# Second mixture-of-experts layer: POOL makes each column of row indices just ahead of its scatter, with no bound and no limit on scatters in flight; a weight load and the gate steps stand earlier

## The chip, the cores and the metric

The kernel runs on one core of one Trainium2 chip. The metric is the device time in microseconds (us) of one execution. Before the change three executions took 1654.24, 1641.04 and 1637.95 us; their median is 1641.04 us. The execution that the profiler recorded took 1636.4 us.

## The reference, cut to what matters

Four blocks in turn, each added to its own input: an RWKV time-mix, a mixture-of-experts layer (MoE), a retention attention, and the same MoE with the same weights again. There are 4096 tokens of width 256; the MoE has 64 experts of hidden width 64, and each token goes to 4 of them, beside two shared experts.

```
x = x + attn_a(layernorm(x)); x = x + ffn(layernorm(x))
x = x + attn_b(layernorm(x)); x = x + ffn(layernorm(x))

ffn:  logits = flat @ router_w
      topk_idx = top_k(logits + router_bias, 4)
      topk_scores = softmax(logits) at topk_idx, divided by their sum
      routed = sum over the 4 experts e of score_e * (silu(flat @ wg[e]) * (flat @ wu[e])) @ wd[e]
      return routed + shared experts
```

## The kernel before, in words

The four blocks are written by hand, engine by engine, with semaphores; nothing reorders what is written. One function, `experts`, writes both MoE layers. `scatters` is False for the first of them and True for the second. A layer has three parts.

**Routing.** The 4096 x 4 = 16384 (token, choice) pairs are sorted by expert into slots: 192 tiles of 128 slots, of which 8192 slots stay empty (padding). POOL writes each token's row to its slot with indirect DMAs (L967), one column of 128 indices at a time, each made just before by a small operation on POOL (L966). A slot row of `slots_x` carries 256 values of x and, behind them, for its 4 choices, the expert and the row of `pairs_y` that the result belongs to. At the same time the shared experts are computed in FB blocks of tokens: `multiply` (L1080) and `add_down` (L1086) on DVE, and at the end of the part DVE turns the chosen logits into gates (L1154 to L1160: maximum, subtraction, ACT's exponential at L913, sum, reciprocal, product) before it hands over.

**Expert stage.** It goes over NP = 96 pairs of tiles; the engines work on several pairs at once.

- SP loads pair n of `slots_x` into a ring of eight (L1197). Before these loads go far it also loads a last piece of the down weights `w_d` (L1212) and, in the second layer, `every_expert`, the expert of each tile (L1207).
- PE transposes x (L1233), multiplies by the gate and up weights (`hidden`, L1244), and by the down weights (`down`, L1257).
- ACT copies the transposed x out of PSUM (`keep_xt`, L1286), takes silu (L1292), and copies down weights into place (`stage_down`, L1302).
- DVE copies the gate and up weights of a tile's expert into place (`gate_up`, L1186), multiplies silu by up (L1390), and copies y from PSUM into a ring of four pairs, `ytile` (`keep_y`, L1398), once the scatters of pair n - 4 have landed (`y_out`).
- Second layer: for every two pairs, DVE finds the row of `pairs_y` for each slot (`find_targets`, four operations, L1378 to L1381). A padding slot gets NOWHERE = 32768. POOL scatters each y tile to `pairs_y` (L1327), two indirect DMAs a pair, 192 in all. Ahead of them it waits for the targets, for `keep_y`, and for the landing of pair n - 2 (L1324 and L1325); the bound of 16383 makes the DMA leave out the padding rows.
- First layer: y goes to its slots with plain stores from SP, and POOL shares the weight copies (L1186, L1349).

**Sum.** In the second layer, when all is scattered, SP loads `pairs_y` a block of tokens at a time, and DVE adds the four rows of each token, times its gates, to the residual (L512), which is then stored.

The retention block between the two layers gathers the first layer's rows with indirect DMAs back to back (L484).

Of the kernel before, what the change touches and what calls it, by code (L numbers as in the profile page):

```python
# [21 lines left out]
P = 128  # L22
# [424 lines left out]
class Slots:  # L447
# [5 lines left out]
    def __init__(self, nc, tokens, width, experts, choices):  # L453
# [5 lines left out]
        self.y_of = nc.dram_tensor("pairs_y", (self.pairs, width), F32, kind="Internal").ap()  # L459
# [3 lines left out]
class Choices:  # L463
# [24 lines left out]
    def load(self, sp, t):  # L488

        self.free(sp, t)  # L490
        rows = self.k.slots.y_of.rearrange("(t p i) d -> t p i d", p=P, i=self.K)
        sp.dma_start(self.ring[:, t % self.G], rows[t]).then_inc(self.sem(f"in{t % self.G}_0"), 16)
# [42 lines left out]
def experts(nc, k, phase, turn, scatters, early, sum_tiles, router_w, router_bias, w_gu, w_d, sw_gu, sw_d, out=None, first=None):  # L535
# [86 lines left out]
    if scatters:  # L622
        every_expert = arena.take(NX).bitcast(I32)
        hits = arena.take(4, K)
        target = arena.take(4)
        goes_to = every_expert
    elif out is None:
        assert arena.at <= arena.floats
# [29 lines left out]
    with ExitStack() as ctx:  # L658
# [318 lines left out]
        def route_vector(dve):  # L977
# [109 lines left out]

            def name_pages():
# [45 lines left out]
            for n in range(FB):  # L1134
# [7 lines left out]
                if n + 1 < FB:  # L1142
                    multiply(n + 1, 0)
                if a < NB:
# [8 lines left out]
            add_down(FB - 1, 1)  # L1153
            steps.link(dve.tensor_reduce(gate_max, gate, AX_X, ALU.max))  # L1154
            steps.link(dve.tensor_tensor(gate, gate, gate_max.unsqueeze(2).to_broadcast([P, NT, K]), ALU.subtract))
            dve.sem_inc(sem("gates_shifted"), 1)
# [3 lines left out]
            steps.link(dve.tensor_tensor(gate, gate, gate_sum.unsqueeze(2).to_broadcast([P, NT, K]), ALU.mult))  # L1160
            dve.wait_ge(sem("sht_ready"), SH * FB)
# [29 lines left out]
        def experts_sync(sp):  # L1191
# [12 lines left out]
            load(0)  # L1204
            load(1)
# [3 lines left out]
            for n in range(2, XRING):  # L1209
                load(n)  # L1210
            first, end = BLK * (NB - 1) * W // D, BLK * NB * W // D
            sp.dma_start(wd[0:F, first:end], w_d[first:end].rearrange("e f d -> f e d")).then_inc(k.wd_in, 16)  # L1212
# [105 lines left out]
        def experts_gpsimd(pool):  # L1318
            if scatters:
                for n in range(NP):  # L1320
# [3 lines left out]
                    if n >= 2:  # L1324
                        pool.wait_ge(exp_sem(f"y_out{(n - 2) % YRING}"), Y_LANDED * ((n - 2) // YRING + 1))  # L1325
                    for j in range(2):
                        pool.indirect_dma_start(  # L1327
                            out=slots.y_of, in_=ytile[:, n % YRING, j, :], in_offset=None, bounds_check=slots.pairs - 1,
                            oob_is_err=False, out_offset=bass.IndirectOffsetOnAxis(
# [1512 lines left out]
```

## Time and profile before

| | us |
|---|---|
| median of three executions (1637.95 to 1654.24) | 1641.04 |
| profiled execution, its own time | 1636.4 |
| its span, first to last instruction | 1634.7 |
| second layer: routing ends, SP's first load of the expert stage | at 1235.96 |
| second layer: first scatter of y | at 1254.19 |
| second layer: last scatter of y | at 1564.69 |

The profiled execution is 1.7 us longer than its span and 4.6 us shorter than the median. PE is busy for 80% of the span, DVE for 67%, POOL for 60%, ACT for 42%; these are averages over five blocks with different limits. A row of the time line gives the start, the duration, the engine, the line of the kernel, the operation, its output and input, and in square brackets how long the engine had been idle and what released it. A start is counted from the beginning of the span.

### The profile page before, as it was taken

The page shows a single profiled execution, that of the slowest core. Times are in us where ns is not written, and L with a number is a line of the kernel's source. Part 1 is how long each engine was busy: PE and PEld are TensorE (multiplying, and loading weights), DVE is VectorE, ACT ScalarE, POOL GpSimd, SP SyncE. Part 2 cuts the span into 40 slices and gives each one's busy share as a digit, 9 for nine tenths or more (in the row PEclk, how much of TensorE's full clock was granted, in tenths as well). Part 3 has the DMA queues.
Part 4 walks back from the last instruction along what each step waited for, and adds up shares of the span by engine and source line. Part 5 has one row for each costly group of instructions (what it writes and reads, how often), then busy time and mean ns, then how long its engine had stood idle before and what let it go on. Part 6 is the DMA issues. An engine that isn't in the chain of part 4 may idle for free. (4 is left out here: it accounts for less than half of the span.)

```text
span 1634.7 us, 24686 instructions
## 1 busy us (share of the span) xinstructions
PE 1302.1 (80%) x7408; PEld 892.7 (55%) x7408; DVE 1090.8 (67%) x2756; ACT 686.4 (42%) x1464; POOL 985.5 (60%) x1308
## 2 busy tenths in 40 slices
PE   7788567993699996899898987689987867886751
PEld 3344434662588883555555655446655655665521
DVE  5899787773366662466767877587744756765658
ACT  6999311220466662333233532222214545665410
POOL 4999478887555546465656433478882656666610
PEclk9899678997799997899999998699998889999876
DMA  9900352225688876112121101542227545543168
GB/s 359 405 2 0 119 203 83 98 93 148 190 286 268 274 248 211 53 40 68 34 69 31 51 4 48 203 176 93 96 96 195 166 133 162 172 149 114 30 248 305
DMA packets 109398, 233.83 MB, mean 143 GB/s; under 512 B 21543, under 2 KB 43470, under 8 KB 108756
## 3 DMA queue, kind: packets, MB, share of 16 engines
q1 hardware_dynamic: 81076, 164.03, 29.9%
q0 software_dynamic: 27648, 68.23, 12.3%
q8 instruction: 62, 1.02, 0.3%
q14 instruction: 68, 0.56, 0.1%
q10 hardware_dynamic: 544, 0.00, 0.0%
HBM read 125.44 MB, written 115.11 MB: 147 GB/s over the span
## 5 line engine op out<-in xcount | busy, mean ns | idle before, releaser
L967 POOL DMA_INDIRECT slots_x<-arena,slot x240 | 247.7, 1032 | 67.3 <-POOL slot L966 56.8
L1327 POOL DMA_INDIRECT pairs_y<-arena x192 | 189.4, 986 | 149.1 <-issue 71.7
L1244 PE MATMUL moe_narrow<-arena 128*128 128x128 f32 x1536 | 221.9, 291 | 16.9 <-DVE arena L1390 8.3
L1390 DVE TENSOR_TENSOR arena<-arena,moe_narrow 64x128 f32<-64x128 f32 x384 | 111.6, 291 | 177.0 <-ACT arena L1292 141.7
L1244 PEld LDWEIGHTS moe_narrow<-arena 128*128 128x128 f32 x1536 | 201.3, 204 | 27.7 <-issue 25.2
L762 PE MATMUL moe_wide<-arena 128*128 128x512 f32 x416 | 198.2, 623 | 19.1 <-DVE arena L1080 19.1
L1233 PE MATMUL moe_narrow<-ident,arena 128*128 128x128 f32 x768 | 132.6, 300 | 79.7 <-DMA arena<-slots_x 38.5
L1286 ACT ACTIVATE arena<-moe_narrow 128x512 f32<-128x512 f32 x192 | 114.6, 597 | 165.4 <-remote 68.5
L484 POOL DMA_INDIRECT arena<-slots_y,slot x128 | 125.4, 980 | 81.7 <-DMA arena<-slots_y,slot 40.2
L1233 PEld LDWEIGHTS moe_narrow<-ident,arena 128*128 128x128 f32 x768 | 90.6, 151 | 131.6 <-issue 128.8
L1398 DVE COPY arena<-moe_wide 128x512 f32<-128x512 f32 x192 | 128.2, 689 | 29.6 <-DMA pairs_y<-arena 10.6
L1257 PE MATMUL moe_wide<-arena 64*128 64x256 f32 x768 | 129.9, 436 | 15.7 <-DVE arena L1398 14.6
L762 PEld LDWEIGHTS moe_wide<-arena 128*128 128x128 f32 x416 | 81.5, 201 | 105.3 <-issue 104.1
L1302 ACT ACTIVATE arena<-arena 64x256 f32 x288 | 118.5, 411 | 27.7 <-PE moe_wide L1257 10.7
L865 ACT ACTIVATE arena<-moe_wide 128x512 f32<-128x512 f32 x52 | 31.1, 597 | 235.5 <-PE moe_wide L762 232.7
L1186 POOL COPY arena<-arena 128x256 f32 x192 | 70.9, 397 | 79.0 <-PE moe_narrow L1244 71.9
L512 DVE SCALAR_TENSOR_TENSOR residual<-arena,gate,residual 128x256 f32<-128x256 f32 x240 | 101.6, 496 | 24.2 <-DMA arena<-pairs_y 15.9
L773 PE MATMUL moe_narrow<-arena 128*128 128x256 f32 x416 | 98.0, 388 | 9.4 <-DVE arena L1080 7.7
L2095 PE MATMUL ret_pj<-arena 128*128 128x512 f32 x192 | 90.7, 614 | 9.5 <-ACTq L2284 5.3
L773 PEld LDWEIGHTS moe_narrow<-arena 128*128 128x128 f32 x416 | 78.3, 193 | 23.3 <-DVE arena L1080 9.3
L1257 PEld LDWEIGHTS moe_wide<-arena 64*128 64x128 f32 x768 | 65.6, 195 | 38.3 <-issue 19.7
L2546 DVE TENSOR_TENSOR arena<-ret_sc,arena 128x512 f32<-128x512 f32 x128 | 79.4, 682 | 5.6 <-PE ret_sc L2142 1.8
(342 smaller groups left out, 2463.1 us busy)
## 6 DMA issues: line engine op xcount, KB each, us to landing
arena<-slots_x SPq DMA_DIRECT2D x192, 264.0 KB, 3.7
slots_x<-arena SPq DMA_DIRECT2D x48, 528.0 KB, 15.8
slots_y<-arena SPq DMA_DIRECT2D x96, 256.0 KB, 3.3
arena<-w_gu SPq DMA_DIRECT2D x2, 8192.0 KB
arena<-pairs_y SPq DMA_DIRECT2D x32, 512.0 KB, 4.6
residual<-x SPq DMA_DIRECT2D x8, 512.0 KB
arena<-sw_gu SPq DMA_DIRECT2D x4, 1024.0 KB, 5.0
slots_x<-arena,slot POOLq DMA_INDIRECT x256, 2.4
```

Of the source, the lines that this page charges most:

```text
L484: pool.indirect_dma_start(out=self.ring[:, t % self.G, i, :], in_=self.k.slots.y, out_offset=None, in_offset=bass.IndirectOffsetOnAxis(ap= ...
L762: last = pe.matmul(bank[:, :], sgu[:, h, at:at + P], xnt[n % TRING][:, h, :], start=h == 0, stop=h == KH - 1)
L773: last = pe.matmul(down_ps[:, i, :], sht[:, (SH * n + m) % HRING, at:at + P], sd[:, m, :], start=m == 0, stop=m == SH - 1)
L967: pool.indirect_dma_start(out=x_slots, in_=xn[:, t, :], in_offset=None, out_offset=bass.IndirectOffsetOnAxis(ap=slot[:, t, i:i + 1], axis=0))\
L1233: last = pe.transpose(xt_ps[n % 2][:, (j * KH + h) * P:(j * KH + h + 1) * P], xin[:, n % XRING, j, h * P:(h + 1) * P], k.ident[:, :])
L1244: last = pe.matmul(h_ps[n % 2][:, j * P:(j + 1) * P], weights[:, n % 3, j, h, :], xt[:, n % XTRING, (j * KH + h) * P:(j * KH + h + 1) * P] ...
L1257: last = pe.matmul(y_ps[n % 2][:, j, 0:D], ht[rows, n % HTRING, j * P:(j + 1) * P], wd_pair[rows, n % HTRING, :], start=True, stop=True)
L1286: act.activation(xt[:, n % XTRING], xt_ps[n % 2][:, :], ACT.Copy).then_inc(exp_sem("xt_read"), 1)
L1302: act.activation(wd_pair[j * F:(j + 1) * F, n % HTRING, :], down_of(held[n][j]), ACT.Copy)\
L1327: pool.indirect_dma_start(out=slots.y_of, in_=ytile[:, n % YRING, j, :], in_offset=None, bounds_check=slots.pairs - 1, oob_is_err=False, o ...
L1390: product = dve.tensor_tensor(ht[j * F:(j + 1) * F, n % HTRING, cols], sig[F:2 * F, n % 2, cols], h_ps[n % 2][F:2 * F, cols], ALU.mult)
L1398: dve.tensor_copy(ytile[:, n % YRING], y_ps[n % 2][:, :, 0:D]).then_inc(exp_sem("y_kept"), 1)
```

## The change

1. **Indices and scatters (second layer).** `find_targets` loses its fourth operation; its sum goes straight into the column `target_of`. POOL makes the index column itself, one TENSOR_SCALAR on 128x1 ahead of each scatter: it adds NOWHERE and takes the minimum with a column `unused`, made once by an IOTA (128x8). The scatter waits for that operation. A padding slot now gets a row behind the 16384 real ones, one of 8 x 128 extra rows that `pairs_y` has been given. The scatter has no bound any more, so the padding rows are written. POOL no longer waits for the landing of pair n - 2; `keep_y` still waits for that of pair n - 4.
2. **Gate steps (both layers).** Maximum and subtraction go ahead of the last but one `add_down`, and sum, reciprocal and product ahead of the last.
3. **Order of SP's loads (both layers).** Three loads of x, then the piece of `w_d`, then (second layer) `every_expert`, then the other loads of x.

```diff
-        self.y_of = nc.dram_tensor("pairs_y", (self.pairs, width), F32, kind="Internal").ap()
+        self.y_of = nc.dram_tensor("pairs_y", (self.pairs + 8 * P, width), F32, kind="Internal").ap()
...
+            def shift_gates():
+                steps.link(dve.tensor_reduce(gate_max, gate, AX_X, ALU.max))
+                steps.link(dve.tensor_tensor(gate, gate, gate_max.unsqueeze(2).to_broadcast([P, NT, K]), ALU.subtract))
+                dve.sem_inc(sem("gates_shifted"), 1)
...
                 if n + 1 < FB:
                     multiply(n + 1, 0)
+                else:
+                    shift_gates()
                 if a < NB:
                     choose(a)
                 add_down(n, 0)
...
-            add_down(FB - 1, 1)
-            steps.link(dve.tensor_reduce(gate_max, gate, AX_X, ALU.max))
...
             dve.wait_ge(sem("gate_exps"), 1)
             steps.link(dve.tensor_reduce(gate_sum, gate, AX_X, ALU.add))
             steps.link(dve.reciprocal(gate_sum, gate_sum))
             steps.link(dve.tensor_tensor(gate, gate, gate_sum.unsqueeze(2).to_broadcast([P, NT, K]), ALU.mult))
+            add_down(FB - 1, 1)
...
             sp.wait_ge(sem(f"landed{NB - 1}"), LANDED)
-            load(0)
-            load(1)
+            for n in range(3):
+                load(n)
+            first, end = BLK * (NB - 1) * W // D, BLK * NB * W // D
+            sp.dma_start(wd[0:F, first:end], w_d[first:end].rearrange("e f d -> f e d")).then_inc(k.wd_in, 16)
             if scatters:
                 sp.dma_start(every_expert, slots.expert.rearrange("(o n) -> o n", o=1).to_broadcast([P, NX]))\
                     .then_inc(exp_sem("every_expert"), 16)
-            for n in range(2, XRING):
+            for n in range(3, XRING):
                 load(n)
-            first, end = BLK * (NB - 1) * W // D, BLK * NB * W // D
-            sp.dma_start(wd[0:F, first:end], w_d[first:end].rearrange("e f d -> f e d")).then_inc(k.wd_in, 16)
...
+                columns = Chain(pool, exp_sem("column_steps"))
+                columns.link(pool.iota(unused, [[P, 2 * YRING]], base=slots.pairs, channel_multiplier=1,
+                                       allow_small_or_imprecise_dtypes=True))
...
                     pool.wait_ge(exp_sem("y_kept"), n + 1)
-                    if n >= 2:
-                        pool.wait_ge(exp_sem(f"y_out{(n - 2) % YRING}"), Y_LANDED * ((n - 2) // YRING + 1))
                     for j in range(2):
+                        column = slice(2 * n + j, 2 * n + j + 1)
+                        at = (2 * n + j) % (2 * YRING)
+                        columns.link(pool.tensor_scalar(goes_to[:, column], target_of[:, column], float(slots.NOWHERE),
+                                                        unused[:, at:at + 1], ALU.add, ALU.min))
                         pool.indirect_dma_start(
-                            out=slots.y_of, in_=ytile[:, n % YRING, j, :], in_offset=None, bounds_check=slots.pairs - 1,
-                            oob_is_err=False, out_offset=bass.IndirectOffsetOnAxis(
-                                ap=goes_to[:, 2 * n + j:2 * n + j + 1], axis=0))\
+                            out=slots.y_of, in_=ytile[:, n % YRING, j, :], in_offset=None,
+                            out_offset=bass.IndirectOffsetOnAxis(ap=goes_to[:, column], axis=0))\
                             .then_inc(exp_sem(f"y_out{n % YRING}"), 16)
...
-                steps.link(dve.tensor_reduce(target, hits, AX_X, ALU.add))
-                steps.link(dve.tensor_scalar(goes_to[:, 2 * n:2 * n + 4], target, float(slots.NOWHERE), None, ALU.add))
+                steps.link(dve.tensor_reduce(target_of[:, 2 * n:2 * n + 4], hits, AX_X, ALU.add))
```

POOL's instructions where the second layer's routing ends and its expert stage begins, before (x192 stands for that many alike):

```order
L966 TENSOR_TENSOR slot<-slot,arena 128x1
L967 DMA slots_x<-arena,slot 24576x264
L1327 DMA pairs_y<-arena 16384x256 x192
L658 UNCONDITIONAL_BRANCH
L70 ISA
```

and after the change, where the last two rows are repeated for each of the 192 columns (L967 and L968 are what L966 and L967 were):

```order
L967 TENSOR_TENSOR slot<-slot,arena 128x1
L968 DMA slots_x<-arena,slot 24576x264
L1326 IOTA arena 128x8
L1335 TENSOR_SCALAR arena<-arena 128x1
L1337 DMA pairs_y<-arena 17408x256
```

A stretch of 192 scatters with nothing between them has become the pattern that routing already had: a small operation and an indirect DMA in turn.

SP's queue at the start of the second layer's expert stage, before:

```order
L698 DMA arena<-w_d 64x23x256
L1197 DMA arena<-slots_x 128x528 x2
L1207 DMA arena<-slots_expert 128x192
L1197 DMA arena<-slots_x 128x528 x6
L1212 DMA arena<-w_d 64x5x256
L1197 DMA arena<-slots_x 128x528 x88
```

and after:

```order
L699 DMA arena<-w_d 64x23x256
L1202 DMA arena<-slots_x 128x528 x3
L1212 DMA arena<-w_d 64x5x256
L1214 DMA arena<-slots_expert 128x192
L1202 DMA arena<-slots_x 128x528 x93
```

The piece of `w_d` has gone past five loads of x and past `every_expert`; `every_expert` has gone behind one load of x and behind that piece.

DVE at the end of the second layer's routing, before (L1080 is `multiply`, L1086 `add_down`, the rest the gate steps):

```order
L1080 TENSOR_TENSOR arena<-arena,moe_wide 128x512 x2
L1086 TENSOR_TENSOR residual<-residual,moe_narrow 128x512 x2
L1154 TENSOR_REDUCE arena<-gate 128x32
L1155 TENSOR_TENSOR gate<-gate,arena 128x128
L1158 TENSOR_REDUCE arena<-gate 128x32
L1159 RECIPROCAL arena<-arena 128x32
L1160 TENSOR_TENSOR gate<-gate,arena 128x128
L1179 TENSOR_LOAD arena
```

and after:

```order
L1081 TENSOR_TENSOR arena<-arena,moe_wide 128x512 x2
L1090 TENSOR_REDUCE arena<-gate 128x32
L1091 TENSOR_TENSOR gate<-gate,arena 128x128
L1087 TENSOR_TENSOR residual<-residual,moe_narrow 128x512
L1162 TENSOR_REDUCE arena<-gate 128x32
L1163 RECIPROCAL arena<-arena 128x32
L1164 TENSOR_TENSOR gate<-gate,arena 128x128
L1087 TENSOR_TENSOR residual<-residual,moe_narrow 128x512
L1184 TENSOR_LOAD arena
```

All five gate steps now stand ahead of the last `add_down`, and two of them ahead of the last but one.

## Rows read from the trace of the kernel before

**Rows 1.** The page's costliest groups: the scatters of y.

```profile
L1327 POOL DMA_INDIRECT pairs_y<-arena x192 | 189.4, 986 | 149.1 <-issue 71.7
```

**Rows 2.** Time line of POOL: first scatter and the last pair's two.

```profile
1254.19 1.00 POOL L1327 DMA_INDIRECT pairs_y<-arena  x1 [27.01 <-DVE arena L1398]
...
1563.40 0.98 POOL L1327 DMA_INDIRECT pairs_y<-arena  x1 [0.30 <-issue]
1564.69 0.99 POOL L1327 DMA_INDIRECT pairs_y<-arena  x1 [0.30 <-issue]
```

**Rows 3.** Chain that ended last, 1250 to 1566: shares, one of its pieces.

```profile
by line: issue 24.9%; another core or an unknown queue 13.9%; PE moe_narrow L1244 12.8%; DMA pairs_y<-arena 6.5%; PE moe_wide L1257 6.5%; PE moe_narrow L1233 6.2%; DVE arena L1398 5.2%; DVE arena L1186 4.7%; DVE arena L1390 3.8%; POOL pairs
...
1306.11 6.97 another core or an unknown queue
```

**Rows 4.** Time line of all engines, 1304 to 1317.

```profile
1307.16 1.06 PE L1244 MATMUL moe_narrow<-arena 128*128 128x128 f32 x8
...
1313.16 0.60 ACT L1286 ACTIVATE arena<-moe_narrow 128x512 f32<-128x512 f32 x1 [7.05 <-remote]
1313.91 1.09 PE L1233 MATMUL moe_narrow<-ident,arena 128*128 128x128 f32 x4 [5.06 <-ACT arena L1286]
...
1316.28 0.98 POOL L1327 DMA_INDIRECT pairs_y<-arena  x1 [4.58 <-DVE arena L1398]
```

**Rows 5.** Waits of ACT, 1250 to 1557 (us in total, times, longest).

```profile
ACT arena L1286 <- remote: 68.5, 19, 7.1
```

**Rows 6.** Waits of ACT, 616 to 1040, the retention block.

```profile
ACT arena L2310 <- remote: 28.5, 7, 5.8
```

**Rows 7.** Waits of ACT, 1040 to 1230, the second layer's routing: first of five.

```profile
ACT arena L865 <- PE moe_wide L762: 125.1, 28, 7.8
...
```

**Rows 8.** POOL's instructions grouped by line, 1042 to 1228, second layer's routing.

```profile
L967 POOL DMA_INDIRECT slots_x<-arena,slot x112 | 114.6, 1023 | 31.3 <-POOL slot L966 26.3 <-issue 5.0
L966 POOL TENSOR_TENSOR slot<-slot,arena 128x1 int32<-128x1 int32 x112 | 29.5, 264 | 6.1 <-DVEq L1059 1.4 <-ACT L836 1.3
```

**Rows 9.** Time line of POOL in the second layer's routing.

```profile
1066.45 0.46 POOL L966 TENSOR_TENSOR slot<-slot,arena 128x1 int32<-128x1 int32 x1
...
1221.72 0.98 POOL L967 DMA_INDIRECT slots_x<-arena,slot  x1 [0.28 <-POOL slot L966]
...
1223.21 0.98 POOL L967 DMA_INDIRECT slots_x<-arena,slot  x1 [0.28 <-POOL slot L966]
```

**Rows 10.** One line's own view: L966 (ns, minimum, median, maximum).

```profile
L966 POOL TENSOR_TENSOR slot<-slot,arena x240: 186/196/1269, 206.2 to 1225.7; 128x1 int32<-128x1 int32 x120
```

**Rows 11.** Chain that ended last: two neighbouring groups of `hidden`.

```profile
1274.73 0.89 PE moe_narrow L1244 x8
1276.84 0.89 PE moe_narrow L1244 x8
```

**Rows 12.** Time line of all engines where routing ends, 1233 to 1253.

```profile
1233.21 0.69 DVE L1086 TENSOR_TENSOR residual<-residual,moe_narrow 128x512 f32<-128x512 f32 x1 [3.89 <-PE moe_narrow L773]
...
1235.56 0.29 DVE L1160 TENSOR_TENSOR gate<-gate,arena 128x128 f32<-128x128 f32 x1
1235.96 0.82 SPq L1197 DMA_DIRECT2D arena<-slots_x  x2
...
1240.99 0.17 DVE L1378 TENSOR_TENSOR arena<-arena 128x16 f32<-128x16 f32 x1 [2.55 <-DMA arena<-slots_expert]
...
1241.62 0.61 SPq L1212 DMA_DIRECT2D arena<-w_d  x1
...
1248.19 0.86 ACT L1302 ACTIVATE arena<-arena 64x256 f32 x2 [1.89 <-DMA arena<-w_d]
...
1252.62 0.69 DVE L1398 COPY arena<-moe_wide 128x512 f32<-128x512 f32 x1
```

**Rows 13.** Time line where the first layer's expert stage begins, 416 to 432.

```profile
428.44 0.39 POOL L1349 COPY arena<-arena 64x256 f32 x1 [8.24 <-DMA arena<-w_d]
```

**Rows 14.** Chain that ended last: the piece behind the last scatter.

```profile
1564.69 4.90 DMA pairs_y<-arena
```

More of the change, by code:

```diff
@@ L490, in load @@
         self.free(sp, t)
-        rows = self.k.slots.y_of.rearrange("(t p i) d -> t p i d", p=P, i=self.K)
+        rows = self.k.slots.y_of[0:self.k.slots.pairs].rearrange("(t p i) d -> t p i d", p=P, i=self.K)
         sp.dma_start(self.ring[:, t % self.G], rows[t]).then_inc(self.sem(f"in{t % self.G}_0"), 16)
@@ L622, in experts @@
     if scatters:
-        every_expert = arena.take(NX).bitcast(I32)
+        target_of = arena.take(NX)
+        every_expert = target_of.bitcast(I32)
         hits = arena.take(4, K)
-        target = arena.take(4)
         goes_to = every_expert
+        unused = arena.take(2 * YRING)
     elif out is None:
@@ L1152, in route_vector @@
                     name_pages()
-            add_down(FB - 1, 1)
-            steps.link(dve.tensor_reduce(gate_max, gate, AX_X, ALU.max))
-            steps.link(dve.tensor_tensor(gate, gate, gate_max.unsqueeze(2).to_broadcast([P, NT, K]), ALU.subtract))
-            dve.sem_inc(sem("gates_shifted"), 1)
             dve.wait_ge(sem("gate_exps"), 1)
```

## The prediction

> **What bounds the kernel now.** The changed scatters all lie in the second layer's expert stage, so I read that stage and not the averages. The page's group of the scatters gives 189.4 us of work on POOL, 986 ns each, and 149.1 us in which POOL sat idle ahead of them [rows 1]. POOL's time line gives the length of the stage: first scatter at 1254.19, first scatter of the last pair at 1563.40, so 95 steps in 309.2 us, 3.25 us a pair [rows 2]. A scatter followed at once by the next costs 0.99 + 0.30 = 1.29 us, 2.58 us a pair, so POOL is not what sets 3.25 throughout. Two neighbouring groups of `hidden` on the chain start 2.11 us apart [rows 11]: undisturbed, the engines ahead of POOL are faster still. Something stops them.
>
> The chain of waits names it. In this stretch of 316 us, 13.9% (44 us) stands against "another core or an unknown queue", in pieces of up to 7 us [rows 3]; there is only one core. The time line shows such a piece: PE's `hidden` ends at 1308.22, ACT's copy, which waits for that work's semaphore, starts only at 1313.16 ("remote"), PE goes on at 1313.91, and POOL, which had had work until then, gets its next pair at 1316.28 after 4.58 us idle [rows 4]. Among ACT's waits this case counts 19 times, 68.5 us [rows 5]. PE's report of finished work is what comes late, not the work.
>
> Where else does that happen? In the retention block, where POOL also issues indirect DMAs back to back (L484): 7 times, 28.5 us [rows 6]. In the second layer's routing, where POOL issues 112 indirect DMAs with one small operation of its own ahead of each, the list of ACT's waits has five entries and none is remote [rows 7]. That is the pattern that the change gives the scatters. I take it that reports come late while POOL issues indirect DMAs with nothing between them; the trace shows the coincidence, not the cause.
>
> The 6.5% "DMA pairs_y" of the chain [rows 3] is the other limit: waits for the landing of earlier scatters, which the change takes off POOL.
>
> **The change part by part.** 1. The column on POOL. The nearest rows are L966 and L967, the same pattern. The best case is 1221.72 to 1223.21, 1.49 us a column [rows 9]; the mean is (114.6 + 29.5 + 31.3) / 112 = 1.57 us [rows 8]. With late reports gone and the limit of two pairs lifted, POOL is the slowest engine, at two columns a pair. The 95 steps then take 190 x 1.487 = 282.6 to 190 x 1.566 = 297.5 us, against 309.2: a gain of 26.6 to 11.7 us. I take 1.51, near the best, because the median of L966 is 196 ns, its value in the best case, and the mean is lifted by few long ones [rows 10]: 286.9 us, **-22.3 us**.
>
> 2. What is late next. Without POOL's wait, `keep_y` still waits for the landing of pair n - 4. One turn of that ring is 4 x 3.02 = 12 us; inside it lie `keep_y` (0.69), two columns (3.0) and the landing, up to 4.90 after the second scatter's start [rows 12, 14], 8.6 us together. So 3.4 us are left for the landings to get longer. They will, as 8192 padding rows of 1 KB are now written that were left out: 8.4 MB, 29 GB/s over the stage. I cost this at nothing inside the stage; if that cover were gone, DVE's `keep_y` would wait, and with it L1186 and L1390 queued behind it on DVE, and PE. POOL's own new wait, for its small operation, is the 0.28 us in the rows of L967 [rows 9] and is counted. Behind it only scatters are queued.
>
> 3. DVE loses one operation of 0.17 us for every two pairs (taken from its neighbour L1378 [rows 12]), 8 us in all. DVE is not the bound here, so I count nothing. The IOTA runs while POOL waits 27.0 us for the first y [rows 2]: nothing.
>
> 4. Gate steps. The last `add_down` ends at 1233.90 (1233.21 + 0.69), the last gate step at 1235.85, and SP's first load follows 0.11 later [rows 12]. DVE idled 3.89 us ahead of that `add_down`; the steps together are shorter than that, so they fit there, and 1.95 us go. In the first layer POOL's routing ends later than DVE's, so I count nothing there.
>
> 5. The piece of `w_d`. It is issued at 1241.62 and ACT's first copy of down weights waits 1.89 us for it at 1248.19 [rows 12]. It passes five loads of x and `every_expert` and goes out some 4 us earlier, so the wait goes; but `every_expert`, for which DVE waited until 1240.99 [rows 12], comes up to 1 us later, and its DMA with it. I take 1.55 of the 1.89. With the gate steps the second layer's first `keep_y` (1252.62) comes **3.5 us** earlier; bounds 0.5 (the other loads take the gain) and 5 (one more us off the later loads' cover). As POOL is then the bound from its first scatter on, this counts in full.
>
> 6. First layer. POOL waits for the same piece of `w_d` until 428.44 [rows 13]. There it passes two loads of x (five stood ahead of it, three do now). The stage is then limited by other work, so I take **-1 us**, between 0 and -2.
>
> 7. End. The second scatter of the last pair comes 1.49 instead of 1.29 us after the first, +0.2, and its padding rows are now written; the landing at 4.90 [rows 14] is on the chain, so a longer one costs in full. I take **+1 us**, from 0.2 to 2.5.
>
> Sum: -22.3 - 3.5 - 1 + 1 = -25.8 us, against the profiled execution's own 1636.4 us: 1610.6. The three executions timed lie 1.5 to 18 us above that profiled one and their median 4.6 above it; I add the 1.5 of the nearest: **1612 us**. The same bounds all one way give 1636.4 - 26.6 - 5 - 2 + 0.2 = 1603.0 and 1636.4 - 11.7 - 0.5 + 2.5 = 1626.7, with the 1.5 some 1604.5 to 1628.
>
> **The rivals.** *The late reports stay.* They may belong to this stage's traffic and not to what POOL does between scatters; routing has other loads and other waits, so that no ACT wait there is remote is weak evidence, and the retention block's seven [rows 6] come with a gather, not a scatter. Then the stalls set the stage still. POOL idles 149.1 - 27.0 - 191 x 0.30 = 65 us in the stage [rows 1, 2], and its extra 190 x (1.51 - 1.29) = 42 us of columns fit into that. The stage keeps its 309.2, and what is left is 1636.4 - 3.5 - 1 + 1 = 1633, with the 1.5 some 1634 us.
>
> *The small operation is held up.* L966 lasted 1269 ns once [rows 10] and 0.46 us at 1066.45 [rows 9], where 0.20 is usual: POOL's operation can wait for something. In the expert stage DVE copies weights all the time (L1186), which it did not do in routing. The point from which this decides is a column of (309.2 + 3.5) / 190 = 1.65 us, above which the stage and its front together lose. If the 0.46 were the rule, a column is 1.49 + 0.26 = 1.75, the stage 332.5 us, and the time 1636.4 + 23.3 - 3.5 - 1 + 1 = 1656, with the 1.5 some 1658 us. For it speaks that the mean in routing, 1.57, is already above the best; against it, that the median there is 196 ns with DVE far from idle. The Trainium skill, SBUF — State Buffer, section "Who interferes with whom", states a rule that speaks for this rival: DVE shares one pair of ports with GpSimd, and a DVE copy in its fast modes, or a DVE operation with two inputs from SBUF against a GpSimd operation that reads SBUF, holds it for the whole instruction while the other waits. By that rule every column that meets a DVE copy would be long; the trace's 1269 ns agrees with it, its median of 196 ns says that such meetings are rare, so it moves the chance a little and the sum not at all.
>
> **How the numbers follow.** Forecast 0.68, late reports stay 0.22, small operation held up 0.10. The forecast's own range is 1603 to 1628. To leave out no more than two in ten, the range must reach the first rival at 1634: 1602 to 1635. About 1% (16 us) is what a measurement of this kernel can tell from no change. Faster by more than that means under 1624.6: the forecast but for its slowest corner, 0.66. Within 1%: that corner and the first rival, 0.24. Slower: the second, 0.10.
>
> **What would show it.** Right: ACT's waits on "remote" in the stage gone or a handful; POOL's group of scatters with idle time of little more than its own 0.28 us each, columns 1.49 to 1.57 us apart from first to last; the first scatter near 1250.7 and the last pair's near 1537.5; no wait of ACT for `w_d`. The first rival would show the remote pieces on the chain still, and POOL's columns with idle pieces of 3 to 5 us. The second would show L1335 well over 0.3 us on average. Wrong in a way not priced: `keep_y` waiting for landings, which would mean that the padding rows cost more than the 3.4 us of slack in the ring.

## The result, and the profile after

Ten executions of the changed kernel took 1655.51 to 1671.17 us, median 1659.49, against 1638.48 for ten of the kernel before: ratio 1.013, 95% interval 1.0097 to 1.0162. It is **slower by 1.3%** where 1612 us, 1.8% faster, was forecast. The profiled execution has a span of 1654.0 us, 19.3 more than before.

The time lines of the two kernels, cut at the same four events, say where the 19.3 us lie. First the changed kernel's, at the end of the second layer's routing and at the scatters (L1087 is `add_down`, L1202 the loads of x, L1406 `keep_y`, L1335 POOL's new operation, L1337 the scatter):

```profile
1228.46 0.69 DVE L1087 TENSOR_TENSOR residual<-residual,moe_narrow 128x512 f32<-128x512 f32 x1 [3.05 <-PE moe_narrow L774]
1229.59 1.30 SPq L1202 DMA_DIRECT2D arena<-slots_x  x3
1231.26 0.61 SPq L1212 DMA_DIRECT2D arena<-w_d  x1
...
1244.38 0.69 DVE L1406 COPY arena<-moe_wide 128x512 f32<-128x512 f32 x1
...
1246.01 1.08 POOL L1337 DMA_INDIRECT pairs_y<-arena  x1 [0.29 <-POOL arena L1335]
...
1581.13 1.07 POOL L1337 DMA_INDIRECT pairs_y<-arena  x1 [0.29 <-POOL arena L1335]
1582.85 1.07 POOL L1337 DMA_INDIRECT pairs_y<-arena  x1 [0.29 <-POOLq L687]
```

Beside [rows 2, 12]: SP's first load comes 6.4 us earlier (1229.59 against 1235.96), the first scatter 8.2 us earlier (1246.01 against 1254.19). Then the gain is lost: from the first scatter to the last pair's first it takes 1581.13 - 1246.01 = 335.1 us, against 309.2, so 25.9 more. The rest is 0.4 for the last pair's second scatter and 1.1 behind it. (Such stretches of single executions are not exact to the us: the kernel before and e5 below run the same code up to the second layer's scatters, and the retention block's first gather starts at 620.52 in one and at 618.15 in the other.)

What the stage waits for has changed altogether. ACT's waits, 1250 to 1557:

```profile
ACT arena L1291 <- PE moe_narrow L1249: 113.6, 73, 4.0
ACT arena L1291 <- issue: 19.8, 15, 4.0
```

The 19 waits on "remote" [rows 5] are gone; ACT now waits for PE's `hidden`, which is held up from behind. POOL's groups, 1244 to 1585:

```profile
L1337 POOL DMA_INDIRECT pairs_y<-arena x192 | 209.1, 1089 | 59.9 <-POOL arena L1335 48.3 <-DVE arena L1406 9.5 <-issue 1.8
L1335 POOL TENSOR_SCALAR arena<-arena 128x1 int32<-128x1 f32 x192 | 59.1, 308 | 26.4 <-DVE arena L1406 15.9
```

Without the 15.9 us ahead of the first column, that is 209.1 + 59.1 + 59.9 + 10.5 = 338.6 us for 192 columns, 1.764 us each, with idle time of 0.37 us a column where the pattern itself has 0.34 (0.29 ahead of the scatter and 0.05 ahead of the operation, in the rows below). Nothing starves POOL any more: it is the bound from first to last, as forecast, but at 1.764 us a column and not at 1.51. Its time line shows where the difference sits:

```profile
1272.03 0.30 POOL L1335 TENSOR_SCALAR arena<-arena 128x1 int32<-128x1 f32 x1
1272.62 1.07 POOL L1337 DMA_INDIRECT pairs_y<-arena  x1 [0.29 <-POOL arena L1335]
1273.74 0.30 POOL L1335 TENSOR_SCALAR arena<-arena 128x1 int32<-128x1 f32 x1
1274.33 1.06 POOL L1337 DMA_INDIRECT pairs_y<-arena  x1 [0.29 <-POOL arena L1335]
```

Beside the rows of routing [rows 9, 10], the operation lasts 0.30 instead of 0.20 us and the scatter 1.07 instead of 0.98. The lines' own views say that this is the rule (nanoseconds: minimum, median, maximum):

```profile
L1335 POOL TENSOR_SCALAR arena<-arena x192: 302/303/472, 1245.3 to 1582.3; 128x1 int32<-128x1 f32 x192
```

```profile
L1337 POOL DMA_INDIRECT pairs_y<-arena x192: 1053/1067/1182, 1246.0 to 1582.8; - x192
```

The shortest of 192 scatters is longer than the usual one before. So two questions were open: what makes the column dear, and what took the late reports away.

### The profile page after: what moved, and what is told of

Its sections match the earlier page's. It is cut to its first block and busy times, and to the rows that moved or that the text cites. A ratio compares the mean times of both kernels' runs of the same rounds, so it can differ in the third digit from the quotient of the medians.

```text
span 1654.0 us, 24592 instructions
## 1 busy us (share of the span) xinstructions
PE 1293.2 (78%) x7408; PEld 883.9 (53%) x7408; DVE 1080.8 (65%) x2708; ACT 686.1 (41%) x1464; POOL 1070.2 (65%) x1501
## 5 line engine op out<-in xcount | busy, mean ns | idle before, releaser
L968 POOL DMA_INDIRECT slots_x<-arena,slot x240 | 246.9, 1029 | 67.5 <-POOL slot L967 55.8
L1337 POOL DMA_INDIRECT pairs_y<-arena x192 | 209.1, 1089 | 59.9 <-POOL arena L1335 48.3
L1249 PE MATMUL moe_narrow<-arena 128*128 128x128 f32 x1536 | 216.7, 286 | 31.0 <-DVE arena L1398 29.2
L1249 PEld LDWEIGHTS moe_narrow<-arena 128*128 128x128 f32 x1536 | 193.8, 198 | 45.3 <-issue 40.7
L1406 DVE COPY arena<-moe_wide 128x512 f32<-128x512 f32 x192 | 128.4, 689 | 115.0 <-DMA pairs_y<-arena 111.0
L484 POOL DMA_INDIRECT arena<-slots_y,slot x128 | 131.4, 1026 | 82.7 <-DMA arena<-slots_y,slot 42.2
L1238 PE MATMUL moe_narrow<-ident,arena 128*128 128x128 f32 x768 | 127.0, 290 | 37.1 <-DMA arena<-slots_x 37.1
L1238 PEld LDWEIGHTS moe_narrow<-ident,arena 128*128 128x128 f32 x768 | 86.1, 145 | 85.6 <-issue 83.4
L774 PEld LDWEIGHTS moe_narrow<-arena 128*128 128x128 f32 x416 | 78.2, 193 | 23.4 <-DVE arena L1081 9.5
```

Of the source, the lines that this page charges most:

```text
L484: pool.indirect_dma_start(out=self.ring[:, t % self.G, i, :], in_=self.k.slots.y, out_offset=None, in_offset=bass.IndirectOffsetOnAxis(ap= ...
L774: last = pe.matmul(down_ps[:, i, :], sht[:, (SH * n + m) % HRING, at:at + P], sd[:, m, :], start=m == 0, stop=m == SH - 1)
L968: pool.indirect_dma_start(out=x_slots, in_=xn[:, t, :], in_offset=None, out_offset=bass.IndirectOffsetOnAxis(ap=slot[:, t, i:i + 1], axis=0))\
L1238: last = pe.transpose(xt_ps[n % 2][:, (j * KH + h) * P:(j * KH + h + 1) * P], xin[:, n % XRING, j, h * P:(h + 1) * P], k.ident[:, :])
L1249: last = pe.matmul(h_ps[n % 2][:, j * P:(j + 1) * P], weights[:, n % 3, j, h, :], xt[:, n % XTRING, (j * KH + h) * P:(j * KH + h + 1) * P] ...
L1337: pool.indirect_dma_start(out=slots.y_of, in_=ytile[:, n % YRING, j, :], in_offset=None, out_offset=bass.IndirectOffsetOnAxis(ap=goes_to[: ...
```

## The experiments

The kernels ran on several chips, each beside runs of the kernel before on the same chip. Its median was 1638 us beside the changed kernel, 1644 or 1645 beside e1 to e8 and 1656 or 1657 beside e9 to e13, so ratios are compared. The other columns come from one profiled execution each. "Stage" is the time from the first scatter to the first scatter of the last pair, "distance" that between the starts of two scatters that nothing holds up, "remote" the waits of ACT's `keep_xt` on remote in the second layer's stage, in us (times). A wait is put down to remote when the report that ended it came over 1.5 us behind the end of PE's work, so shorter delays are not in that column.

| kernel | ratio to before, 95% interval | stage, us | distance, us | remote |
|---|---|---|---|---|
| before | 1 | 309.2 | 1.29 | 68.5 (19) |
| changed | 1.013 (1.0097 to 1.0162) | 335.1 | 1.71 | none |
| e1_add_zero | 0.983 (0.9771 to 0.9889) | 290.0 | 1.49 | 14.4 (11) |
| e2_bound_back | 1.0727 (1.0672 to 1.0782) | 439.2 | 2.21 | none |
| e3_dve_columns | 1.0003 (0.9974 to 1.0032) | 322.4 | 1.27 | 92.9 (20) |
| e4_moves_only | 0.9956 (0.9927 to 0.9985) | 317.2 | 1.29 | 86.4 (21) |
| e5_before_with_op | 1.0474 (1.0431 to 1.0518) | 390.5 | 2.00 | none |
| e6_op_once_a_pair | 0.9938 (0.9896 to 0.9981) | 304.6 | 1.29 and 1.47 in turn | 66.3 (24) |
| e7_scalar_int | 1.0003 (0.997 to 1.0036) | 314.2 | 1.60 | none |
| e8_scalar_float | 0.997 (0.9936 to 1.0003) | 314.7 | 1.61 | none |
| e9_limit_back | 0.9807 (0.9755 to 0.986) | 299.6 | 1.49 | 41.2 (17) |
| e10_bound_back_tt | 1.038 (1.0326 to 1.0434) | 391.1 | 2.00 | none |
| e11_op_unrelated | 1.0036 (0.9998 to 1.0074) | 339.7 | 1.38 | 114.2 (24) |
| e12_two_ops_no_wait | 0.9965 (0.993 to 0.9999) | 325.3 | 1.41 | 88.0 (27) |
| e13_three_ops_no_wait | 0.9826 (0.9796 to 0.9857) | 297.7 | 1.54 | 1.2 (1) |

**e1_add_zero: the same pattern with the operation of routing.** DVE makes the whole column in one more operation; POOL adds an integer zero to it ahead of the scatter.

```diff
-                        columns.link(pool.tensor_scalar(goes_to[:, column], target_of[:, column], float(slots.NOWHERE),
-                                                        unused[:, at:at + 1], ALU.add, ALU.min))
+                        columns.link(pool.tensor_tensor(goes_to[:, column], goes_to[:, column], zero, ALU.add))
...
-                steps.link(dve.tensor_reduce(target_of[:, 2 * n:2 * n + 4], hits, AX_X, ALU.add))
+                steps.link(dve.tensor_reduce(target, hits, AX_X, ALU.add))
+                at = 2 * n % (2 * YRING)
+                steps.link(dve.scalar_tensor_tensor(goes_to[:, 2 * n:2 * n + 4], target, float(slots.NOWHERE),
+                                                    unused[:, at:at + 4], ALU.add, ALU.min))
```

> The changed kernel, but DVE makes the whole index column (sum, then NOWHERE added and the minimum with the unused rows in one operation), and POOL's operation ahead of each scatter is an integer TENSOR_TENSOR that adds a zero, the form of L966. Theory (the column became dear by its own parts: TENSOR_SCALAR 0.303 us instead of 0.196, scatter 1.067 instead of 0.985): the operation falls to 0.20, a column from 1.764 to 1.66 us, the stage from 335 to 315 us, the time from 1659.5 to about 1640; no wait of ACT on remote in the stage. Rival (POOL is held up by DVE's work, whatever the form): the operation stays near 0.30 and the time at 1659.

1613.98 us, a ratio of 0.983 against the changed kernel's 1.013: 3.0% or some 49 us apart, more than the 20 expected, because the scatter also fell back. That no wait on remote would be left did not come true: 14.4 us in 11 waits are. POOL's groups in the second layer's stage:

```profile
L1338 POOL DMA_INDIRECT pairs_y<-arena x192 | 189.5, 987 | 57.9 <-issue 45.4 <-POOL arena L1337 12.3 <-POOLq L689 0.3
L1337 POOL TENSOR_TENSOR arena<-arena 128x1 int32<-128x1 int32 x192 | 39.6, 206 | 21.4 <-DVE arena L1410 15.4
```

and the two lines' own views:

```profile
L1337 POOL TENSOR_TENSOR arena<-arena x192: 193/195/343, 1244.1 to 1535.8; 128x1 int32<-128x1 int32 x192
```

```profile
L1338 POOL DMA_INDIRECT pairs_y<-arena x192: 983/983/1077, 1244.8 to 1536.3; - x192
```

(189.5 + 39.6 + 57.9 + 6.0) / 192 = 1.526 us a column, and the stage is 1534.81 - 1244.78 = 290.0 us. Per column, the difference of 0.238 us to the changed kernel is 0.102 in the scatter, 0.102 in the operation and 0.03 in gaps. The rival that POOL is held up by DVE whatever the form is out. With e9 and e13, whose ratios of 0.981 and 0.983 can't be told from its own, this is the fastest kernel of the study: 1.7% under the one before.

**e7_scalar_int and e8_scalar_float: what about the operation is dear.** Both keep e1's order of work and swap only the operation.

```diff
-                        columns.link(pool.tensor_tensor(goes_to[:, column], goes_to[:, column], zero, ALU.add))
+                        columns.link(pool.tensor_scalar(goes_to[:, column], goes_to[:, column], 0, None, ALU.add))
```

> The version with the integer addition of zero, but as a TENSOR_SCALAR on the same integers with the zero as an immediate. If the kind of operation is what made the changed kernel's column dear: operation near 0.30, scatter behind it 1.067, about 1659. If it is the conversion from float to integer, or the operand read from a column: 0.20 and 0.983, 1614.

```diff
-                        columns.link(pool.tensor_tensor(goes_to[:, column], goes_to[:, column], zero, ALU.add))
+                        columns.link(pool.tensor_scalar(goes_to[:, column], target_of[:, column], float(slots.NOWHERE), None,
+                                                        ALU.add))
```

> POOL's operation is a TENSOR_SCALAR from float to integer that adds NOWHERE as an immediate; the minimum is made by DVE. It is the changed kernel's operation without the operand read from a column and without the second step. If that operand or step is the price: 0.20 and 0.983, 1614. If the conversion or the kind of operation is: 0.30 and 1.067, 1659.

Neither came out wholly one way. The two agree with each other (stages of 314.2 and 314.7 us), so the conversion from float to integer shows no cost. The integer one's own views:

```profile
L1337 POOL TENSOR_SCALAR arena<-arena x192: 228/228/502, 1244.3 to 1560.2; 128x1 int32<-128x1 int32 x192
```

```profile
L1338 POOL DMA_INDIRECT pairs_y<-arena x192: 1048/1062/1177, 1244.9 to 1560.7; - x192
```

The kind of operation decides about the scatter: behind a TENSOR_SCALAR its median is 1062 ns on either type, behind a TENSOR_TENSOR 983. The operation itself is 228 ns, 33 more than the 195 of e1; the changed kernel's second step with its operand from a column makes it 303. Stages of 290.0, 314.2 and 335.1 us for e1, e7 and the changed kernel split the loss of 45 us: 24 for the kind of operation, 21 for the second step.

**e2_bound_back, e5_before_with_op, e10_bound_back_tt: the bound.** e2 puts a bound back on the changed kernel's scatters, e10 the same on e1's; e5 adds e1's operation to the kernel before, with its bound and its limit.

```diff
                             out=slots.y_of, in_=ytile[:, n % YRING, j, :], in_offset=None,
+                            bounds_check=slots.pairs + 8 * P - 1, oob_is_err=False,
```

> The changed kernel with a bound on the scatters again, at the last of the extra rows, so that all rows are still written. If the missing bound is what makes the scatter last 1.067 us instead of 0.985: the scatters fall to 0.985, 190 x 0.082 = 15.6 us less, 1644. If something else does (the written padding rows, the fresh column): they stay at 1.067 and the time at 1659.

> The version with the integer addition of zero, with a bound on the scatters again at the last extra row, and no limit. If the bound costs 0.5 us behind POOL's own operation whatever that operation is: columns 2.0 us apart instead of 1.53, the stage 380 us, about 1704. If the limit shared in that price: columns of 1.6 to 1.9 us, 1630 to 1685.

The diff of e5, to the kernel before:

```diff
+                columns = Chain(pool, exp_sem("column_steps"))
+                columns.link(pool.memset(zero, 0))
...
                     for j in range(2):
+                        column = slice(2 * n + j, 2 * n + j + 1)
+                        columns.link(pool.tensor_tensor(goes_to[:, column], goes_to[:, column], zero, ALU.add))
                         pool.indirect_dma_start(
```

> The kernel before with one thing added: POOL's integer TENSOR_TENSOR (plus zero) ahead of each scatter; bound, limit and all else as before. Theory (that operation by itself takes the late reports away): ACT's waits on remote fall from 68.5 us to under 20. The time then tells what the bound costs behind an operation of POOL's own: if nothing, a column is 1.5 us, the stage 290 us and the time some 1620; if as much as in the run with the bound put back on the changed kernel (scatters 2.2 us apart instead of 1.71, 0.5 us a column), the stage is 380 us and the time about 1715. Rival (the reports come late because of bound or limit): remote waits stay at 50 us or more.

The first expectation for e2 fell: the bound is not what the scatter's length comes from (their mean stayed at 1066 ns). The second had that right but not the time: the bound made the stage 104 us longer. e10 has the same on its time line, behind a TENSOR_TENSOR:

```profile
1401.61 0.21 POOL L1337 TENSOR_TENSOR arena<-arena 128x1 int32<-128x1 int32 x1
1402.60 1.00 POOL L1338 DMA_INDIRECT pairs_y<-arena  x1 [0.78 <-issue]
```

The gap between POOL's operation and its scatter is 0.78 us with a bound and 0.28 without (e1), at about the same duration of both. One column of e1:

```profile
1400.43 0.20 POOL L1337 TENSOR_TENSOR arena<-arena 128x1 int32<-128x1 int32 x1
1400.90 0.99 POOL L1338 DMA_INDIRECT pairs_y<-arena  x1 [0.28 <-issue]
```

e5 and e10 have stages of 390.5 and 391.1 us, with the limit and without it. So a bound costs 0.5 us a column where POOL's own operation stands between, and next to nothing where scatters follow each other (1.29 us before, with a bound; 1.27 in e3, without). Whether it is the operation between or the scatter's wait for it that makes the bound dear is not shown: no run has a bound and an operation without the wait. In this pattern, taking the bound away is worth 100 us; the prediction had no term for it.

**e9_limit_back: the limit.** e1 with POOL's wait for the landing of pair n - 2.

```diff
                     pool.wait_ge(exp_sem("y_kept"), n + 1)
+                    if n >= 2:
+                        pool.wait_ge(exp_sem(f"y_out{(n - 2) % YRING}"), Y_LANDED * ((n - 2) // YRING + 1))
```

> The version with the integer addition of zero, with POOL's wait for the landing of pair n - 2 put back. If that limit had a price of its own beside the late reports: landings are seen up to 6.4 us after the second scatter's start and pair n comes 4.5 us after that of pair n - 2, so up to 1.9 us a pair, 180 us in all; with the 2 to 4 us that most landings take, 0 to 20 us: 1614 to 1635. If the limit cost nothing: 1614.

Ratio 0.981 against e1's 0.983: no price that the times show, although the profiled execution has 41 us of waits on remote and a stage of 299.6 us, where e1's has 14 and 290.0.

**e4_moves_only: the other two parts.** The kernel before with the gate steps and the piece of `w_d` moved.

```diff
-            add_down(FB - 1, 1)
-            steps.link(dve.tensor_reduce(gate_max, gate, AX_X, ALU.max))
...
+            add_down(FB - 1, 1)
             dve.wait_ge(sem("sht_ready"), SH * FB)
...
+            first, end = BLK * (NB - 1) * W // D, BLK * NB * W // D
+            sp.dma_start(wd[0:F, first:end], w_d[first:end].rearrange("e f d -> f e d")).then_inc(k.wd_in, 16)
```

> The kernel before with only the gate steps and the w_d piece moved; targets and scatters as before. Theory: the first scatter comes 3.5 us earlier from the second layer and 3 us from the first layer; the stage from first scatter to last keeps its 309 us; 1638.5 - 6.5 = 1632. Rival (the stage's end is set by something that doesn't start with the first scatter): 1638.

Ratio 0.9956, 7 us: as expected. In its profiled execution the first `keep_y` lies 3.4 us earlier than before, 13.25 us behind SP's first load instead of 16.66, but the stage is 317.2 us long instead of 309.2: where late reports set the pace, single executions differ by more than these moves are worth, and only the ratio of many shows them.

**e3, e6, e11, e12, e13: what makes PE's reports late.** e3 takes POOL's operation out of e1. e6 keeps it once for the two columns of a pair. e11 keeps it, but on a scratch column, and the scatter doesn't wait for it. e12 adds a memset of one element to e11, e13 a second addition as well.

```diff
                     for j in range(2):
                         column = slice(2 * n + j, 2 * n + j + 1)
-                        columns.link(pool.tensor_tensor(goes_to[:, column], goes_to[:, column], zero, ALU.add))
```

> The changed kernel, but DVE makes the whole index column and POOL issues its scatters back to back, with no bound and no limit. Theory (POOL's own operation between the scatters is what took the late reports away): ACT's waits on remote come back, 10 to 20 of them in the stage, and the stage is no shorter than about 300 us although POOL's floor is 190 x 1.37 = 260: about 1625 to 1635. Rival (the lifted bound or limit took them away): no remote waits, POOL bound at 1.37 us a column, 75 us less than the changed kernel, about 1585.

```diff
+                        if j == 0:
+                            both = slice(2 * n, 2 * n + 2)
+                            columns.link(pool.tensor_tensor(goes_to[:, both], goes_to[:, both],
+                                                            zero.to_broadcast([P, 2]), ALU.add))
```

> The version with the integer addition of zero, but one such operation for the two columns of a pair, so that every second scatter follows the one before it at once. If an operation at every second scatter is enough to keep the reports in time: a pair costs 0.98 + 0.30 + 0.98 + 0.28 + 0.24 = 2.78 us, the stage 264 us, the time 1614 - 26 = 1588. If two scatters in a row already bring late reports: remote waits of 30 us or more and 1605 to 1640.

```diff
+                        at = (2 * n + j) % (2 * YRING)
+                        if n >= YRING:
+                            pool.wait_ge(exp_sem("column_steps"), 2 * n + j - 5)
+                        columns.step(pool.tensor_tensor(beside[:, at:at + 1], zero, zero, ALU.add))
```

> The version with the integer addition of zero, but the addition writes a scratch column that nobody reads, and the scatter behind it doesn't wait for it. If an operation of POOL's own between the scatters is enough: remote waits stay under 20 us and the time is 1614 or less (a column 1.3 to 1.53 us, 1575 to 1614). If the scatter's wait is what keeps the reports in time: remote waits of 60 us or more and 1625 to 1645.

```diff
+                        columns.step(pool.tensor_tensor(beside[:, 2 * at + 0:2 * at + 0 + 1], zero, zero, ALU.add))
+                        columns.step(pool.memset(beside[:, 2 * at + 1:2 * at + 1 + 1], 0))
```

> The version with the unrelated addition, with a memset of one element behind it, so that scatters start 1.37 + 0.14 = 1.51 us apart, as in the version with the integer addition of zero (1.49 to 1.53), but still wait for no operation of POOL's. If the distance between scatters sets how many reports come late: remote waits under 30 us, ratio to before about 0.98. If the scatter's wait for POOL's own work does: 80 us or more, ratio 1.00 to 1.03.

```diff
+                        columns.step(pool.tensor_tensor(beside[:, 3 * at + 0:3 * at + 0 + 1], zero, zero, ALU.add))
+                        columns.step(pool.tensor_tensor(beside[:, 3 * at + 1:3 * at + 1 + 1], zero, zero, ALU.add))
+                        columns.step(pool.memset(beside[:, 3 * at + 2:3 * at + 2 + 1], 0))
```

> The same with a second unrelated addition: scatters start 1.37 + 0.24 + 0.14 = 1.75 us apart, as in the changed kernel (1.76), and wait for nothing of POOL's. If the distance sets it: no remote waits, the stage 333 us, ratio about 1.01, as the changed kernel. If the wait does: remote waits of 60 us or more and a ratio of 1.02 to 1.06.

e3 came out as the theory had it, but for a time some us longer than expected: with POOL's operation gone and all else as in e1, the late reports are back, and the stage is 32 us longer although POOL's own floor is lower. ACT's waits in e3 and in e1:

```profile
ACT arena L1292 <- remote: 92.9, 20, 7.0
```

```profile
ACT arena L1293 <- remote: 14.4, 11, 1.9
```

Part of the 32 us may come through PE's clock: its mean granted share over the stage is 0.87 in e3 and 0.96 in e1. Its two levels are 0.5 (1.2 GHz) and 1 (2.4 GHz). In the kernel before PE did nothing from 1308.84 to 1313.91, the wait of [rows 4]; the granted clock is 0.5 from 1313.2 to 1320.1, and `hidden` takes about twice the 1.06 us that it took ahead of the wait:

```profile
1314.93 2.05 PE L1244 MATMUL moe_narrow<-arena 128*128 128x128 f32 x8
```

No run separates the two parts.

But e11 contradicts the theory in its first form: an operation of POOL's own is there, and the late reports stay. e6, with the operation at every second scatter, has them too, as its second expectation said. Two readings of e1 against e11 were left: the scatter's wait for that operation, or the distance between scatters. The distances of e12 and e13 came out shorter than planned, as POOL's small operations overlap: 1.41 and 1.54 instead of 1.51 and 1.75 us. So e12 tells little. e13 speaks against the wait: its scatters wait for nothing of POOL's, they lie 1.54 us apart, and one wait on remote is left. ACT's waits in e11 and e13:

```profile
ACT arena L1294 <- remote: 114.2, 24, 6.2
```

```profile
ACT arena L1294 <- remote: 1.2, 1, 1.2
```

The time line of e13:

```profile
1400.33 0.20 POOL L1341 TENSOR_TENSOR arena<-arena 128x1 int32<-128x1 int32 x1
1400.48 0.19 POOL L1342 TENSOR_TENSOR arena<-arena 128x1 int32<-128x1 int32 x1
1400.60 0.10 POOL L1343 MEMSET arena<- 128x1 int32 x1
1400.86 0.98 POOL L1344 DMA_INDIRECT pairs_y<-arena  x1 [0.16 <-issue]
...
1402.40 0.98 POOL L1344 DMA_INDIRECT pairs_y<-arena  x1 [0.16 <-issue]
```

Over all kernels of the table the waits fall in the same order: 66 us and more at up to 1.41 us, 41 and 14 at 1.49, 1.2 at 1.54, none from 1.60 on. e6, with 1.29 and 1.47 in turn, has 66.

The traces also record the semaphore updates themselves, and these say more than the waits. In the stage, of the recorded updates from PE's transposes, `hidden` and `down`, those that came over 0.2 us behind the end of the work number 157 of 246 before (the longest 7.0 us), 156 of 254 in e3, 106 of 213 in e1, 54 of 184 in e13 (the longest 2.0 us), and none in e7, e8 and the changed kernel. So at 1.54 us the delays are short, not gone. In all fifteen kernels, updates from ACT and DVE are never over 0.02 us late: it is PE's reports alone. One thing does not fit distance alone: in the second layer's routing most columns start 1.49 us apart as well, and none of PE's 58 updates there is late. The runs show the dependence for this stage only.

## Why the prediction was wrong

- **What bounds the kernel**: the reading held. The late reports set the stage before, and where they are gone POOL is the bound. That they "come late while POOL issues indirect DMAs with nothing between them" was too narrow: in this stage their lateness goes with how far apart the scatters start. [rows 4] were also read one turn off: ACT's copy waited for the `hidden` that ended at 1306.10 (it starts at 1304.97 and takes 1.13), not for the one that ended at 1308.22, so that report was 7.0 us late and not 5. That the report is late and not the work, the semaphore updates bear out: those of the two `hidden` stand 0.21 us apart, at 1313.08 and 1313.29, while one `hidden` takes 0.9 to 1.1 us [rows 4, 11]. The rival that the late reports stay fell.
- **Step 1, the column on POOL, is the step that failed.** It priced the column by L966 and L967 as "the same pattern". The pattern was the same, the operation was not: a TENSOR_SCALAR with two steps stands where routing has a TENSOR_TENSOR. The column cost 1.764 us and not 1.51, also outside the bounds of 1.487 and 1.566, and 190 x 0.254 = 48 us is more than the whole miss of the profiled execution, 45 us. e1, with the operation that step 1 had priced, gives 1.526 us a column, a stage of 290.0 us (286.9 was forecast) and 0.983 of the kernel before (the forecast 1612 is 0.982 of the 1641.04 known then). The bounds were too narrow because both ends came from one form of operation, which the diff showed not to be the one added.
- **The rival "the small operation is held up"** gave 1658 us at 1.75 us a column, and 1659.5 was measured at 1.764: the right number by luck, as the reason is another. Had the operation usually been waiting for something, its minimum would lie well under its median; they are 302 and 303 ns. The break-even of 1.65 us a column is borne out: e7 and e8, at 314.2 / 190 = 1.654 and 1.656, have ratios of 1.0003 and 0.997. The Trainium skill, SBUF — State Buffer, section "Who interferes with whom", says that a DVE copy in a fast mode, if it is issued first, keeps GpSimd from the shared ports for the whole instruction. If that happened here, it cost little: the mean of L1335 lies 5 ns over its median, 1 us in all 192, and in e7 the mean of the operation lies 25 ns over its median, 5 us in all. What made the few long ones long is not shown.
- **Step 2**: `keep_y` did come to wait for landings, 111 us in 81 waits of up to 3.3 us:

```profile
DVE arena L1406 <- DMA pairs_y<-arena: 111.0, 81, 3.3
```

  The prediction named these waits as a sign that the padding rows cost more than the slack. The sign was ill chosen: where POOL is the bound, the ring of four pairs fills up and `keep_y` has to wait for it. These waits cost next to nothing, because POOL's group shows no idle piece that they explain: behind its first scatter POOL waited for `keep_y` 33 times, 9.5 us, 0.3 at most, which is the pattern's own gap. How much of the 3.4 us of slack was left is not shown. The bound, for which the prediction had no term, would have cost some 100 us in this pattern (e2, e10); its absence is already in the price of the column, as L967 has none either.
- **Steps 4 and 5, the second layer's front**: -3.5 forecast. From the last `add_down`'s start to SP's first load it is 1.13 us instead of 2.75, and from there to the first scatter 16.42 instead of 18.23: -3.4.
- **Step 6, the first layer**: -1 forecast, -3.0 between the two profiled executions. The first copy of down weights starts at 424.80 instead of 428.44 [rows 13], and the retention block's first gather at 617.54 instead of 620.52. But 0.8 of this lies ahead of the stage, where SP's first load starts at 418.34 instead of 419.16. From that load to the first gather it is 201.4 us before and 200.8 in e5, which has the old order too, 199.2 in the changed kernel, and 198.9 to 202.2 with a mean of 200.4 in all thirteen kernels with the new order. So the forecast of 1 us is about right, and the 3.0 is in part chance.

```profile
424.80 0.39 POOL L1358 COPY arena<-arena 64x256 f32 x1 [5.42 <-DMA arena<-w_d]
```

- **Step 7, the end**: +1 forecast, +1.6 in the profiled execution, 0.4 in the last column and 1.1 behind it; the last landing took 6.31 us instead of 4.90 [rows 14].

```profile
1582.85 6.31 DMA pairs_y<-arena
```

The sum of these: -22.3 had to be +25.9, -3.5 was -3.4, -1 was -3.0, +1 was +1.6; another 1.8 us went between the first gather and the last `add_down`, where the change does nothing. So all terms but step 1's came out within 2 us of their forecast, and that is less than what single executions differ by.

## What to carry to other kernels

Price an added instruction by a row of the same kind of operation, with the same operands; if the trace has none, say that the nearest row is another kind, and widen the bound to both sides: 192 times 0.1 us is already some 20 us. An instruction on the engine that becomes the bound also changes what the next one costs there, so the pair is to be timed, not the one. Where an engine that is not the bound sends DMAs as fast as it can, slowing it down can make the kernel faster, here by 1.7% (e3 and e1): look at who gets its semaphore reports late while it does.

The Trainium skill, GPSIMD Engine Reference, section 4.1 "Engine selection", puts elementwise work on VectorE rather than GpSimd. For the work itself the runs agree (e3, where DVE makes the whole column, has a ratio of 1.0003 against the changed kernel's 1.013); e3 and e1 differ in one idle addition on POOL, and the kernel with it is 1.7% faster, so here the measurement decides for the extra operation.

## What the runs showed of the hardware that was not expected

- In this stage PE's reports come late when POOL starts indirect DMAs close together: at 1.41 us and less ACT waits 66 to 114 us on them, at 1.49 us 14 to 41, at 1.54 us 1.2, and from 1.60 us on no update of PE's is late at all. An operation between is not enough (e11), and the scatter's wait for one is not needed (e13). No run widened the distance without giving POOL work, and in routing 1.49 us brings no late report. Why the reports are late is not shown by any run here; nor was the size of a row changed.
- An indirect DMA right behind a TENSOR_SCALAR on POOL lasts 1062 ns, behind a TENSOR_TENSOR 983 ns, with the same rows written (e7, e1).
- A bound on an indirect DMA adds 0.5 us behind an operation of POOL's own, with the wait for it, and next to nothing between DMAs that follow each other (e10 and e5; e3 and before).
